# An attention and expert kernel: values of four heads on array tiles, units woven, the cumulation moved behind the next projection

## The diff under test

Scores of the narrow attention no longer run over zero-padded queries of four heads: a mask of 384 columns is written first, and each head's keys and queries, 32 rows of the array, are added to it. Values of four heads are multiplied one after the other on four strips of 32 columns. Probabilities have four buffers in place of two, and the gelus' fp32 results more buffers. The cumulation of the gate's logarithm moves from the end of a segment behind the first projection of the next; its split into three float16 parts, and the low half of the gated expert, go from VectorE to GpSimd. The turning of the gated outputs moves ahead of the last unit of v. The lists of TensorE, ScalarE, VectorE and GpSimd are reordered. As before, GpSimd multiplies the wide attention's outputs by their reciprocal roots, and VectorE multiplies by the gate behind it. Also changed, and not shown: the logarithm's series is cut into two stages, the sums of squares into single ones, the order in which names take the PSUM rings follows the lists, the two functions that ScalarE and the one that VectorE used to spread the padded queries are gone, and some setup buffers are shared.

```diff
-        fz, fneg, fe, fd, fr, fw, fw2, fq, fmin, fl = (sb(f"f{i}", [P, TT, H]) for i in range(10))
...
+        fz, fneg, fe, fw, fq, fmin, fl = (sb(f"f{i}", [P, TT, H]) for i in range(7))
...
-        gelu32 = [region(2)[:, 1024 + 2 * i * T:1024 + 2 * (i + 1) * T] for i in range(2)]
+        gelu32 = [region(2)[:, 1024 + 2 * i * T:1024 + 2 * (i + 1) * T] for i in (0, 1, 0, 1)]
+        gelu32 += [tanh_a[:, i, :] for i in range(2)]
...
-        qTb = sb("qTb", [P, 4, 4, T], F16)
+        qTb = sb("qTb", [P, 4, T], F16)
...
         scores_read = [sem(f"scores_read{i}") for i in range(2)]
-        probs_used = [sem(f"probs_used{i}") for i in range(2)]
...
+            step(pool.memset(mask3[:, P:T], 0.0))
+            step(pool.tensor_copy(mask3[:, T:T + P], mask))
...
+            def split_cum(seg):
+                pool.wait_ge(*used(seg, "cum"))
+                pool.wait_ge(cum_stored.sem, seg.of(cum_stored, 0))
+                pool.tensor_copy(c_parts[:, 0, :], c_res[:]).then_inc(cum_split.sem, 1)
+                pool.wait_ge(cum_split.sem, seg.of(cum_split, 1))
+                pool.tensor_tensor(c_res[:], c_res[:], c_parts[:, 0, :], ALU.subtract).then_inc(cum_split.sem, 1)
+                pool.wait_ge(cum_split.sem, seg.of(cum_split, 2))
+                pool.tensor_copy(c_parts[:, 1, :], c_res[:]).then_inc(cum_split.sem, 1)
+                pool.wait_ge(cum_split.sem, seg.of(cum_split, 3))
+                pool.tensor_tensor(c_res[:], c_res[:], c_parts[:, 1, :], ALU.subtract).then_inc(cum_split.sem, 1)
+                pool.wait_ge(cum_split.sem, seg.of(cum_split, 4))
+                pool.tensor_copy(c_parts[:, 2, :], c_res[:]).then_inc(cum_split.sem, 1)
+
+            def swiglu_lo(seg):
+                pool.wait_ge(*used(segments[seg.n - 1], "e1b"))
+                pool.wait_ge(h1_hi.sem, seg.at("E", h1_hi, 1))
+                pool.tensor_tensor(h1[:, 1].rearrange("p c t -> p (c t)"), tanh_b[:],
+                                  h1[:, 0].rearrange("p c t -> p (c t)"), ALU.subtract).then_inc(h1_lo.sem, 1)
...
-            run(pool, square_k(0, 0), ("B", rstd_o), ("B", rstd_b), square_k(0, 1), square_k(1, 0), ("B", square_b),
-                ("B", weight_q), ("B", norm_b), square_k(1, 1),
-                ("X", rstd_a), ("A", lambda s: stack_q(s, 0)),
-                ("A", lambda s: stack_q(s, 1)), ("A", lambda s: stack_q(s, 2)), ("A", lambda s: stack_q(s, 3)),
-                ("E", rstd_f), ("B", square_x2), ("A", lambda s: square_o(s, 0)),
-                ("A", lambda s: square_o(s, 1)), ("B", route), ("A", lambda s: square_o(s, 2)), ("A", norm_o))
+            run(pool, ("A", split_cum), ("E", swiglu_lo), square_k(0, 0), ("B", rstd_o), ("B", rstd_b), square_k(0, 1),
+                ("B", square_b), ("B", weight_q), square_k(1, 0), ("B", norm_b), square_k(1, 1),
+                ("A", lambda s: stack_q(s, 0)), ("A", lambda s: stack_q(s, 1)), ("A", lambda s: stack_q(s, 2)),
+                ("A", lambda s: stack_q(s, 3)), ("X", rstd_a), ("E", rstd_f), ("B", square_x2),
+                ("A", lambda s: square_o(s, 0)), ("A", lambda s: square_o(s, 1)), ("B", route), ("A", lambda s: square_o(s, 2)),
+                ("A", norm_o))
...
                 for p in pairs:
                     slot, n = score_ring.place(seg, f"{block}{p}")
+                    kept, uses = probs_ring.place(seg, f"{block}{p}")
                     act.wait_ge(scores_ready[slot], n + 1)
-                    act.wait_ge(probs_used[slot], probs_ring.place(seg, f"{block}{p}")[1])
-                    if block == "A":
-                        src = score_banks[slot][:, :, 0:3 * P]
-                        act.activation(probs[slot][:], src, ACT.Exp).then_inc(scores_read[slot], 1)
-                    else:
-                        src = score_banks[slot][:].rearrange("p i t -> p (i t)")[:, 0:6 * P]
-                        act.activation(probs[slot][:].rearrange("p i t -> p (i t)"), src, ACT.Exp)\
-                           .then_inc(scores_read[slot], 1)
+                    act.wait_ge(probs_used[kept], uses)
+                    act.activation(probs[kept][:], score_banks[slot][:, :, 0:3 * P], ACT.Exp).then_inc(scores_read[slot], 1)
...
+            def copy_k_pads(seg):
+                kturned, slot = turned_pads(seg, "kpT")
+                act.activation(kTb[:].rearrange("p j t -> p (j t)"), kturned.rearrange("p j t -> p (j t)"), ACT.Copy)\
+                   .then_inc(work_freed[slot], 1)
+
+            def copy_q_pads(seg):
+                qturned, slot = turned_pads(seg, "qpT")
+                act.activation(qTb[:, 0], qturned[:, 0], ACT.Copy).then_inc(q_spread.sem, 1)
+                act.activation(qTb[:, 1:4].rearrange("p j t -> p (j t)"), qturned[:, 1:4].rearrange("p j t -> p (j t)"),
+                               ACT.Copy).then_inc(work_freed[slot], 1)
...
-                if n >= 2:
+                if 2 <= n < 4:
                     act.wait_ge(hid_lo.sem, seg.of(hid_lo, LO_PARTS.index(gelus[n - 2]) + 1))
-                act.activation(gelu32[n % 2][:, 0:cols], bank[:, 0:cols], ACT.Gelu).then_inc(hid_hi.sem, 1)
+                if n < 2 or n >= 4:
+                    act.wait_ge(hid_lo.sem, seg.of(hid_lo, 0))
+                if n >= 4:
+                    earlier = segments[seg.n - 1]
+                    if "A" in seg.offset:
+                        act.wait_ge(*used(seg, KG_UNITS[n - 2]))
+                    elif "A" in earlier.offset:
+                        act.wait_ge(*used(earlier, KG_UNITS[n + 2]))
+                act.activation(gelu32[n][:, 0:cols], bank[:, 0:cols], ACT.Gelu).then_inc(hid_hi.sem, 1)
                 act.activation(dst[:, 0].rearrange("p c t -> p (c t)"), bank[:, 0:cols], ACT.Gelu)\
                    .then_inc(work_freed[slot], 1)
...
-            run(act, project_q("q00"), tanh_kg_of("k00"), tanh_kg_of("k01"), gelu_of("e2a", h2a), ("B", copy_hT),
-                tanh_kg_of("k10"), project_q("q01"), copy_qkv(0), copy_qkv(1), gelu_of("e3a", h3a), gelu_of("e2b", h2b),
-                tanh_kg_of("k11"), project_q("q10"), gelu_of("e0", h0), project_q("q11"), gelu_of("e3b", h3b),
-                gelu_of("e2c", h2c), ("B", copy_first_k), ("B", copy_first_q), ("B", fetch_exp),
-                attend_b(0, 1), ("B", copy_other_pads), turn("kT", k_turned, 0), attend_b(2), turn("qT", q_turned, 0),
-                attend_b(3), turn("kT", k_turned, 1), attend_b(4), turn("qT", q_turned, 1), attend_b(5),
-                ("B", lambda s: copy_outT_b(s, 0)),
-                turn("kT", k_turned, 2), attend_b(6), turn("qT", q_turned, 2), turn("kT", k_turned, 3), attend_b(7),
-                turn("qT", q_turned, 3), ("B", lambda s: copy_outT_b(s, 1)),
-                attend_a(0, 1), ("B", copy_aT), attend_a(2, 3), ("B", keep_head), tanh_kg_of("g00"), tanh_kg_of("g01"),
+            run(act, project_q("q00"), gelu_of("e2a", h2a), tanh_kg_of("k00"), tanh_kg_of("k01"), gelu_of("e3a", h3a),
+                gelu_of("e2b", h2b), ("B", copy_hT), tanh_kg_of("k10"), copy_qk(0), copy_qk(1), copy_v(0), copy_v(1),
+                project_q("q01"), tanh_kg_of("k11"), project_q("q10"), project_q("q11"), gelu_of("e0", h0),
+                gelu_of("e3b", h3b), gelu_of("e2c", h2c), ("B", fetch_exp), ("B", copy_k_pads), ("B", copy_q_pads),
+                attend_b(0, 1, 2, 3, 4, 5), turn("kT", k_turned, 0), turn("qT", q_turned, 0), attend_b(6, 7),
+                turn("kT", k_turned, 1), ("B", lambda s: copy_outT_b(s, 0)),
+                turn("qT", q_turned, 1), turn("kT", k_turned, 2), ("B", lambda s: copy_outT_b(s, 1)), turn("qT", q_turned, 2),
+                attend_a(0), turn("kT", k_turned, 3), attend_a(1), turn("qT", q_turned, 3), ("B", copy_aT), attend_a(2, 3),
+                tanh_kg_of("g00"), tanh_kg_of("g01"), ("B", keep_head),
                 attend_a(4), tanh_kg_of("g10"), tanh_kg_of("g11"), attend_a(5), ("X", copy_xT), attend_a(6),
                 ("X", gate), ("B", copy_xfT), attend_a(7), ("B", tanh_e1), ("B", route), ("B", hi_e1), ("B", keep),
-                v_unit(0), v_unit(1), v_unit(2), v_unit(3), ("A", turned_y), ("B", fetch_gelu))
+                v_unit(0), v_unit(1), v_unit(2), ("A", turned_y), v_unit(3), ("B", fetch_gelu))
...
-            run(dve, silu_kg("k00"), ("E", swiglu_lo), ("B", stats_of_o), ("B", layernorm_o), ("B", stats_of_b),
-                ("B", layernorm_b), silu_kg("k01"), ("B", split_hT), silu_kg("k10"), gelu_lo("e2a", h2a),
-                ("A", lambda s: sum_qk(s, 0, "k")), ("B", root_b), gelu_lo("e3a", h3a), gelu_lo("e2b", h2b),
-                silu_kg("k11"), ("B", pads), gelu_lo("e0", h0), ("A", lambda s: sum_qk(s, 0, "q")),
-                ("A", lambda s: sum_qk(s, 1, "k")), ("A", lambda s: sum_qk(s, 1, "q")), ("A", root_qk),
-                ("A", lambda s: scale_qk(s, 0)), ("B", copy_other_q), ("X", stats_x), turn("kT", k_turned, 0),
```

(153 more changed lines are left out.)

97 lines of the change are left out of this document (31 added, 66 removed), and 4 rows, old and new, of the table WORK.

## The computation

```python
x = x + layernorm(L0_attn(layernorm(x)))
x = x + layernorm(L0_ffn(layernorm(x)))

def L0_attn(x):   # 16 heads of 64
    q, k, v = x @ Wq, short_conv(x @ Wk, kconv_w), short_conv(x @ Wv, vconv_w)   # conv of 4 taps, then silu
    q, k = group_rmsnorm(q, qnw, H), group_rmsnorm(k, knw, H)
    cum = cumsum(log_sigmoid(x @ Wf + bf), axis=1)
    scores = q @ k.T * scale + cum[t] - cum[s]          # causal
    out = softmax(scores) @ v
    g = x @ Wg
    return (out / rms(out) * onw * (g * sigmoid(g))) @ Wo

def L0_ffn(x):    # 16 heads of 8
    h = rms(x, n1_w)
    q, k, v = rms(h @ wq.T, qn_w), rms(h @ wk.T, kn_w), h @ wv.T
    ao = softmax(causal(q @ k.T * 8 ** -0.5)) @ v @ wo.T   # first 32 channels set to 0
    x = x + ao
    xf = rms(x, n2_w)
    wts = top-2 softmax weights of xf @ gate_w.T
    o0 = gelu(xf @ e0_up.T) @ e0_down.T
    o1 = silu(xf @ e1_w1.T) * (xf @ e1_w2.T) @ e1_down.T
    o2 = gelu(gelu(gelu(xf @ e2_l1.T) @ e2_l2.T) @ e2_l3.T) @ e2_l4.T
    o3 = gelu(gelu(xf @ e3_down.T) @ e3_up.T) @ e3_out.T
    return x + sum(wts[e] * o[e])                          # first 32 channels set to 0
```

## The kernel as it stood

| | |
|---|---|
| time, median of 3 (lowest to highest) | 3123.05 us (3121.09 to 3125.72) |
| profiled execution, its span | 3120.72 us, 3118.9 us |
| mean granted TensorE clock | 0.955 of full speed |
| TensorE busy | 2644.0 us, 85% |
| VectorE busy | 2330.7 us, 75% |
| ScalarE busy | 1577.5 us, 51% |
| GpSimd busy | 1087.1 us, 35% |

### Profiler output for the unedited kernel

How to read it: one execution, slowest core, us unless ns; L and a number is a source line. 1 busy time by engine, 2 the same in 40 slices (tenths; PEclk the granted TensorE clock), 3 DMA queues, 4 the chain that set the end, 5 groups by cost and what they waited for, 6 DMA issues and landing times. The chain is left out here.

```text
span 3118.9 us, 58754 instructions
## 1 busy us (share of the span) xinstructions
PE 2644.0 (85%) x21376; PEld 1780.3 (57%) x21376; DVE 2330.7 (75%) x6178; ACT 1577.5 (51%) x2880; POOL 1087.1 (35%) x1536
## 2 busy tenths in 40 slices
PE   0688898888898888889888889888888988888965
PEld 0455666655566665566665556666556666555653
DVE  5577777778777778777777877777877777787764
ACT  0245445555545555544555554555554455555443
POOL 3233333333243333333333324333333333332430
PEclk9899999999999999999999999999999999999987
DMA  3110111111011111111111101111101111110110
GB/s 116 45 46 23 30 48 43 48 48 44 13 44 46 45 47 46 26 28 48 43 48 48 44 11 45 46 45 48 46 25 30 48 43 48 48 42 14 43 43 4
DMA packets 125111, 128.36 MB, mean 41 GB/s; under 512 B 30485, under 2 KB 111769, under 8 KB 124569
## 3 DMA queue, kind: packets, MB, share of 16 engines
q1 hardware_dynamic: 100248, 74.22, 8.7%
q0 software_dynamic: 24576, 50.38, 6.2%
HBM read 18.85 MB, written 4.98 MB: 8 GB/s over the span
## 5 line engine op out<-in xcount | busy, mean ns | idle before, releaser
L605 POOL TENSOR_TENSOR o_sb<-arena 128x512 f32<-128x512 f32 x128 | 156.1, 1219 | 498.5 <-DVE arena L1078 498.5
L774 ACT ACTIVATE probs<-scores 128x768 f32<-128x768 f32 x256 | 207.1, 809 | 218.7 <-PE scores L1530 218.7
L734 ACT ACTIVATE tanh_a<-work 128x512 f32<-128x512 f32 x256 | 152.7, 597 | 304.6 <-PE work L1454 301.3
L1454 PE MATMUL work<-w_k,xh 128*128 128x512 f16 x1024 | 304.5, 379 | 0.0
L1646 PE MATMUL pv<-probs,vb 128*32 128x256 f32 (+1 forms) x2048 | 256.4, 379 | 52.6 <-ACT probs L777 52.5
L1528 PE MATMUL scores<-arena 128*128 128x256 f16 (+1 forms) x1024 | 240.3, 246 | 0.0
L1529 PE MATMUL scores<-q,k 70*128 70x256 f16 (+3 forms) x1024 | 227.4, 247 | 0.0
L1078 DVE SCALAR_TENSOR_TENSOR arena<-tanh_a,work 128x512 f32<-128x512 f32 x256 | 172.4, 683 | 61.3 <-ACT tanh_a L734 58.9
L777 ACT ACTIVATE probs<-scores 128x768 f32<-128x768 f32 x256 | 204.4, 811 | 22.2 <-PE scores L1627 21.8
L1646 PEld LDWEIGHTS pv<-probs,vb 128*32 128x32 f32 x2048 | 110.4, 121 | 180.3 <-issue 141.5
L1505 PE MATMUL work<-ident,arena 128*128 128x128 f32 x1024 | 179.9, 309 | 32.6 <-DVE arena L1128 19.1
(11 more groups left out here) (332 smaller groups left out, 7455.6 us busy)
## 6 DMA issues: line engine op xcount, KB each, us to landing
arena<-arena SPq DMA_DIRECT2D x512, 64.0 KB, 2.5
arena<-o_sb POOLq DMA_DIRECT2D x512, 64.0 KB, 2.3
k<-arena SPq DMA_DIRECT2D x256, 64.0 KB, 2.5
q<-o_sb POOLq DMA_DIRECT2D x256, 64.0 KB, 2.3
x_load<-in_L_attn_x SPq DMA_DIRECT2D x32, 128.0 KB, 2.1
x_keep<-in_L_attn_x SPq DMA_DIRECT2D x32, 128.0 KB, 2.1
out<-x_keep SPq DMA_DIRECT2D x32, 128.0 KB, 1.8
arena<-in_L_attn_kconv_w SPq DMA_DIRECT2D x1, 2048.0 KB
```

Source lines behind the costliest of these rows:

```text
L774: act.activation(probs[slot][:], src, ACT.Exp).then_inc(scores_read[slot], 1)
L1454: last = pe.matmul(out_ap, lhs(a, j), rhs(b, j), start=start and n == 0, stop=stop and n == total - 1)
```

## On the chip

Run time went up by 7.3%.

The changed kernel takes 3351.3 us (median of 4, 3350.61 to 3354.02) against 3124.14 us before: 1.073 times the time before, 95% interval 1.0711 to 1.0749. It is slower by 227 us, where 83 us less were forecast.

A forecast was written before the change was run, and what follows sets the result against it. TensorE, busy 85% of the span, was taken as the bound. Values 2 us, scores 0.3, waits together 0 and closer order 0.3 left about 2.6 us a period, 32 times: 83 us, giving 3,040 us, range 2,965 to 3,120.

The forecast's parts named there:

- four heads on four strips: Narrow attention's values on TensorE: four heads sent together on four column strips, counted as 2 us a period saved.
- the wait for the first exponentials: TensorE's wait behind the eight-wide scores: table loaded earlier and four probability buffers should mostly remove its 1.7 us a period.
- that for the cumulation: TensorE's wait for the gate's logarithm: cumulation behind the next sequence's first projection removes its 1.9 us a period.
- the wait for the pads' copies: TensorE's wait before the narrow scores: grows by about 1 us, with whole copies and the exponential's table before it.
- the gated outputs, no longer covered by the last unit of v: Their turning stands ahead of v's last projection, which covered 2.6 us: the 0.5 us wait becomes about 3 us.
- the scores of the narrow attention: Scores of the narrow attention on TensorE: counted as a gain of 0.3 us a period.
- The order is woven closer: Closer order, with VectorE's small work given to GpSimd or dropped: 0.3 us a period counted, without a row.
- a second stretch of low clock: Strongest slower case: strips no more parallel, gated outputs' wait slows TensorE's clock; some 1 us a period more, 3,155 us; slower: 0.14.

## Afterwards

### Why the prediction was wrong

**The main cause.** The new order of the lists made TensorE wait for VectorE in two places, at the experts' end and at the gated outputs, and TensorE then ran at 1.2 GHz for longer. With these two parts of the lists put back, and all the rest of the change kept, the kernel took 3154 us instead of 3351 us. With two more of VectorE's stages moved ahead (the narrow attention's outputs and the residual's normalisation), it took 3059 us, 2.1% less than the kernel before. The loss lies in the order, not in the tiles, the buffers, the work given to GpSimd or the moved cumulation.

**What held.** The prediction said that four heads on four strips would save about 2 us a period. Eight pairs took 0.84 us each, and four groups of four heads take 0.86 us each; counted from start to start at the full clock, 8 x 0.78 = 6.2 us became 4 x 0.79 = 3.2 us, a saving of 3.1 us. The Trainium skill, TensorEngine Tiling (Array Packing), section Tiling Modes, states under Key Properties that tiles operate independently and can load weights and multiply in parallel. The trace agrees: 8 instructions on two strips took 0.84 us, 16 on four took 0.86 us. The prediction also said that the wait for the first exponentials (1.7 us a period) and that for the cumulation (1.9 us) would go, that the wait for the pads' copies would grow by 1 us, and that the gated outputs, no longer covered by the last unit of v, would be waited for some 3 us instead of 0.5. The trace has 0.1, none, 3.0 instead of 2.1, and 3.6 us. These waits together give -1.6 - 1.9 + 0.9 + 3.1 = 0.5 us, where 0 was forecast.

**A small term with the wrong sign.** For the scores of the narrow attention the prediction counted a gain of 0.3 us a period. From the start of a pair's scores to what follows them, the kernel before takes 0.64 us:

```profile
1042.49 0.38 PE L1622 MATMUL scores<-qTb,kTb 128*128 128x512 f16 x1
...
1043.13 0.84 PE L1646 MATMUL pv<-probs,vb 128*32 128x256 f32 x8
```

The changed kernel, which writes the mask first and adds the heads on 32 rows each, takes 0.70 us:

```profile
1005.59 0.50 PE L1628 MATMUL scores<-mask,identb 128*128 128x384 bf16 x2
...
1006.29 0.50 PE L1628 MATMUL scores<-mask,identb 128*128 128x384 bf16 x2
```

Eight pairs lose 0.5 us. Values and scores together gain 2.6 us, near the 2.3 us forecast, and with the 0.5 us of waits the terms that the prediction named come to -2.1 us a period.

**The step that failed.** "The order is woven closer" was booked as a gain of 0.3 us, without a row. It was the largest loss. The change puts the experts' last layers, and the output product behind them, one step of the wide attention later, and on VectorE puts two copies and the next sequence's statistics ahead of their mixing, a normalisation and a third copy ahead of the finish. The residual that the gate's projection waits for hangs on that chain. In the kernel before, one more step of the wide attention stood between the output product and that projection, and the wait was 0.5 us (ten waits between 1000 and 1900 us: total, times, longest):

```profile
PE work L1454 <- DVE x L1262: 5.2, 10, 0.7
```

Now it is 2.7 us, and the output product waits 1.0 us for the same mixing. Waits of about 1 us each for the last gate units, the narrow attention's input and its turned values came with the new order too: +2.2 + 1.0 + 1.2 + 1.0 + 1.1 = 6.5 us a period. That this chain costs so much by itself was shown in the kernel before: with only the experts' end and the mixing made late, it took 3228 us, 3.3% more.

**The low clock, under-priced.** The prediction named a second stretch of low clock, together with strips that save nothing, as its strongest way to lose, and priced it at 1 us a period. (Its 3,155 us for that is the time before plus 32 us, so the whole gain is dropped there; with the strips' 2 us dropped alone, its terms give 0.4 us a period more, 3136 us.) The granted clock was 0.50, that is 1.2 GHz, for 68 us of 900 before and 151 us of 900 in the changed kernel. At 1.2 GHz the same work takes twice as long (two fp16 matmuls of 512 columns took 0.84 us from start to start, 0.43 us at the full clock), so half of that time is lost: 68/900 x 92.2 / 2 = 3.5 us a period became 151/900 x 99.7 / 2 = 8.4 us, 4.9 us more. In the period that was read, the low stretches begin in or right behind the three long waits, of 3.0, 2.7 and 3.6 us; in the kernel before, the one low stretch followed waits of 2.1 and 1.7 us that stand close together, and none followed the wait of 1.9 us ahead of the cumulation.

**The sum.** -2.1 us for the named terms, +6.5 for the waits that were not looked for, +4.9 for the clock: 9.3 us a period, where the period grew by 7.5 us (92.2 to 99.7). The parts overlap. TensorE's idle time as a whole grew from 102 to 149 us of 900, that is from 10.5 to 16.5 us a period: 6.0 us and not 0.5 + 6.5, since small waits of the kernel before went away. And 15 us before and 17 us after of the time at the low clock lie within waits, where they cost nothing, which leaves 4.7 us for the clock. So counted it is -2.6 + 6.0 + 4.7 = 8.1 us; the rest is not accounted for.

**What the parts don't do is add.** The turning of the gated outputs put back alone gave 75 us, the middle of the period (the experts' end and VectorE's mixing, with two turned units) put back alone 57 us, both 197 us. The first alone took idle time away (16.5 to 14.3 us a period), but the time at the low clock did not fall (156 us of 900). The second alone brought that time down to 96 us, but its own order carried a new wait of 1.8 us a period, for the narrow outputs, and the idle time stayed (16.3 us). The last reordering removed that wait. So no single one of the two places can be given a share of its own; why the clock's loss is not shared out between them stays open.

**What stays open.** The time of the tiles alone in the kernel before was not measured; the 3.1 us for the values and the 0.5 us for the scores are read from the traces. Which of the stages in the middle of the period cost how much in the changed kernel was not taken apart. Nor was the 3.0 us wait for the pads' copies tried otherwise, which is the longest one left in the fastest version.

### What to carry to other kernels

When stages are reordered in a program of several in-order lists, follow each result that another engine waits for from its producer to its consumer, and count what stands between them on both engines: a stage moved one step later lost its cover here and cost 3.3% by itself. A short wait before the change is no evidence that there is slack; the wait for the residual was 0.5 us, and with one step less of cover and a later mixing it became 2.7 us. And a wait near 3 us on TensorE can be dearer than its length: in these traces the granted clock fell to 0.50 in or behind such waits and stayed there for some 4 us or more.

### What the runs showed of the hardware

A run of fp32 values on 32-column strips cost nearly the same for 8 instructions on two strips (0.84 us) as for 16 on four (0.86 us), and the order in the queue made no difference: two strips at a time, one pair after the other, took 0.87 us, and the whole kernel 3050 us against 3059 us. That the second pair adds next to nothing, in either order, says that the strips overlapped. Scores on strips of 32 rows, with the mask written first over all rows, were no cheaper than scores over zero-padded queries: 0.70 us a pair against 0.64 us.
